# Inverse transform with copied contiguous weights and 128 moving columns, and layer norms with variances in four column groups

**Profiler page.** How to read it: one execution, slowest core, us unless ns; L and a number is a source line. 1 busy time by engine, 2 the same in 40 slices (tenths; PEclk the granted TensorE clock), 3 DMA queues, 4 the chain that set the end, 5 groups by cost and what they waited for, 6 DMA issues and landing times. The chain is left out here.

```text
span 3173.9 us, 61524 instructions
## 1 busy us (share of the span) xinstructions
PE 2934.6 (92%) x23047; PEld 2305.2 (73%) x23047; DVE 1920.9 (61%) x3796; ACT 1414.5 (45%) x3058; POOL 1065.2 (34%) x1109
## 2 busy tenths in 40 slices
PE   5999998599986989999999999998979998999699
PEld 4777776334443568888888888887868887887555
DVE  5566574678735346666666666664257766775465
ACT  2555555111133235555555555553246675666200
POOL 3455452079713045555555555552000000000000
PEclk9999999799988899999999999998689999999799
DMA  7988762000003333434344343443000000000000
GB/s 176 194 182 191 173 162 64 14 1 1 1 3 116 150 74 79 87 82 88 81 87 88 81 88 82 88 88 91 1 7 1 1 1 1 1 1 1 8 24 30
DMA packets 419407, 213.43 MB, mean 67 GB/s; under 512 B 326260, under 2 KB 398604, under 8 KB 417324
## 3 DMA queue, kind: packets, MB, share of 16 engines
q1 hardware_dynamic: 401248, 199.32, 27.2%
q10 hardware_dynamic: 17868, 10.19, 1.3%
HBM read 177.82 MB, written 52.89 MB: 73 GB/s over the span
## 5 line engine op out<-in xcount | busy, mean ns | idle before, releaser
L1750 DVE TENSOR_TENSOR sl_vl_slot<-sl_psV_slot,sl_vh_slot 128x512 fp32r<-128x512 f32 x1024 | 636.1, 684 | 380.9 <-ACT sl_vh_slot L1732 380.9
L1732 ACT ACTIVATE sl_vh_slot<-sl_psV_slot 128x512 fp32r<-128x512 f32 x1024 | 529.5, 605 | 512.1 <-PE sl_psV_slot L1687 510.7
L1705 PE MATMUL sl_psY_slot<-sl_vl_slot,sp_Mh_sp 64*128 64x512 f32 x2048 | 416.2, 389 | 0.8 <-DVE sl_vl_slot L1750 0.3
L1705 PE MATMUL sl_psY_slot<-sl_vh_slot,sp_Ml_sp 64*128 64x512 f32 x2048 | 413.6, 386 | 0.0
L1705 PE MATMUL sl_psY_slot<-sl_vh_slot,sp_Mh_sp 64*128 64x512 f32 x2048 | 413.4, 386 | 0.0
L1663 POOL TENSOR_TENSOR sl_fl_slot<-sl_f_slot,sl_fh_slot 128x512 fp32r<-128x512 f32 x256 | 336.7, 1315 | 20.4
L1661 POOL CAST sl_fh_slot<-sl_f_slot 128x512 fp32r<-128x512 f32 x256 | 166.4, 650 | 451.6 <-PE sl_psV_slot L1687 450.4
L2108 DVE TENSOR_TENSOR ca_ptl_ca<-ca_psT_ca,ca_pth_ca 128x512 fp32r<-128x512 f32 (+1 forms) x272 | 183.8, 676 | 167.4 <-ACT ca_pth_ca L2045 167.4
L2045 ACT ACTIVATE ca_pth_ca<-ca_psT_ca 128x512 fp32r<-128x512 f32 (+1 forms) x272 | 158.9, 584 | 182.6 <-PE ca_psO_ca L87 178.8
L1705 PEld LDWEIGHTS sl_psY_slot<-sl_vl_slot,sp_Mh_sp 64*128 64x128 f32 x2048 | 206.9, 184 | 38.9 <-issue 12.7
L1705 PEld LDWEIGHTS sl_psY_slot<-sl_vh_slot,sp_Mh_sp 64*128 64x128 f32 x2048 | 206.4, 184 | 26.0
(11 more groups left out here) (398 smaller groups left out, 6224.2 us busy)
## 6 DMA issues: line engine op xcount, KB each, us to landing
sl_f_slot<-filt_hat SPq DMA_DIRECT2D x1024, 64.0 KB, 2.2
na_v_na<-na_windows SPq DMA_DIRECT2D x128, 390.0 KB
na_windows<-na_values SPq DMA_DIRECT2D x160, 113.8 KB, 6.2
na_values<-na_vo_na ACTq DMA_DIRECT2D x32, 260.0 KB, 7.2
u_hat<-fw_o_fwd SPq DMA_DIRECT2D x8, 1024.0 KB, 3.8
sl_u_slot<-u_hat SPq DMA_DIRECT2D x128, 64.0 KB, 2.2
y_hat<-sl_y_slot SPq DMA_DIRECT2D x128, 64.0 KB, 1.8
X<-in_x SPq DMA_DIRECT2D x8, 512.0 KB, 7.8
```

The costliest lines, as they stand in the source:

```text
L1705: mm = e.matmul(psY[half][:, :], left[pl][rows, :], right[pr][rows], start=kc == 0 and k == 0 and x == 0 and z == 0, stop=kc == KC - 1 and ...
L1732: e.activation(v_out(0, n, q), bank(4 * n + q), ACT.Copy).then_inc(S["v_high"], 1)
L1750: e.tensor_tensor(v_out(1, n, q), bank(m), v_out(0, n, q), ALU.subtract).then_inc(S["v_split"], 1)
```

**Old kernel.**

| what | us |
|---|---|
| time, median of 3 runs (3196.85 to 3205.91) | 3201.64 |
| profiled execution: its time / span | 3175.69 / 3173.9 |
| TensorE busy in the span | 2934.6 (92%) |
| VectorE / ScalarE / GpSimd busy | 1920.9 / 1414.5 / 1065.2 |
| granted TensorE clock, mean | 0.952 |
| affine norm: first centring to last addition | 531.5 to 584.4 |
| norm before linear attention | 862.7 to 904.8 |
| norm beside the mixing weights | 968.4 to 1040.4 |
| inverse transform: first product to last addition | 2210.5 to 2267.7 |
| norm before causal attention | 2268.4 to 2311.1 |
| norm before the experts | 2926.4 to 2968.9 |

**Task.**

```python
def _ln_t(v, eps=1e-5):                      # per token, over the 128 channels
    m = jnp.mean(v, axis=-1, keepdims=True)
    s = jnp.var(v, axis=-1, keepdims=True)
    return (v - m) / jnp.sqrt(s + eps)
...
y = (y - mu) / jnp.sqrt(var + EPS) * ln_g + ln_b          # end of layer 0 (affine)
...
t = t + _L2_attn_ref(_ln_t(t), ...)                       # linear attention
t = t + _L2_ffn_ref(_ln_t(t), ...)                        # spectral convolution:
    Uf_p = jnp.fft.rfft(u, n=n, axis=1)
    U_plus = jnp.fft.irfft(Vf[None, :, :, None] * Uf_p[:, :, None, :], n=n, axis=1)[:, :sl]
    ...
    out = jnp.einsum('btkd,k,kde->bte', U_plus, s, Mpp)
t = t + _L3_attn_ref(_ln_t(t), ...)                       # causal attention
t = t + _L3_ffn_ref(_ln_t(t), ...)                        # experts
```

**Change tried.** The variance sums go to four column groups: the sums of 128-token block j of a chunk land in PSUM rows 32j to 32j+31, with 32 columns of weights in place of 128. The 16 chunks are split in four groups of four (`GC`), each with its own deviations, and spreading follows six chunks behind (`LAG`); beside the mixing weights there is one group of 16 and all spreading comes behind it. The reciprocals' high and low parts now share 128 rows through one operation with a sign per row (`second`). GpSimd computes its first two low parts before it waits for the last mix, and VectorE does all four mixes before the deviations.

In the inverse transform ScalarE (10 of 16 groups) and GpSimd (6) copy the weights of eight offsets into a contiguous tile `turned`; the 128x64 table is held twice side by side, and each product but the last of a group moves 128 columns, of which the second 64 are overwritten by the next product.

```diff
 def layer_norm_channels(...):
+    GC, LAG = (NC2, NC2) if beside else (4, 6)
+    NG = NC2 // GC
...
                 def variance(c):
-                    b, u = divmod(c, NCH)
+                    q, at = divmod(c, GC)
                     e.wait_ge(S["squared"], c + 1)
+                    if at == 0 and q >= 2:
+                        e.wait_ge(S["sd_done"], q - 1)
                     for j in range(TPC):
-                        t = u * TPC + j
-                        mm = e.matmul(psV[b][:, :], T["mean_row"][:, 127 - t:255 - t], sq[c % 3][:, j * 128:(j + 1) * 128],
-                                      start=(t == 0), stop=(t == NT - 1))
+                        mm = e.matmul(psV[q % 2][32 * j:32 * (j + 1), :], T["mean_row"][:, 15 - c:47 - c],
+                                      sq[c % 3][:, j * 128:(j + 1) * 128], start=(at == 0), stop=(at == GC - 1))
...
                     variance(c)
-                    if c >= NCH + 2:
-                        spread(c - NCH - 2)
-                for c in range(NCH - 2, NC2):
+                    if c >= LAG:
+                        spread(c - LAG)
+                for c in range(NC2 - LAG, NC2):
                     spread(c)
...
+                def deviation_rows(q):
+                    e.wait_ge(S["sd_done"], q + 1)
+                    e.reciprocal(rstd[q][:, :], sd[q][:, :]).then_inc(S["rstd_done"], 1)
+                    e.wait_ge(S["rstd_done"], q + 1)
+                    e.tensor_copy(high[q][:, :], rstd[q][:, :]).then_inc(S["rows_high"], 1)
+                    e.wait_ge(S["rows_high"], q + 1)
+                    e.scalar_tensor_tensor(rows[q][:, :], high[q][:, :], T["second"][:, 0:1], rstd[q][:, :], ALU.mult, ALU.add)\
+                        .then_inc(S["rows_done"], 1)
...
                 if beside:
...
-                    for i in range(3):
+                    for i in range(4):
                         beside.vector_mix(e, i)
...
+                for q in range(NG):
+                    deviation_rows(q)
+                    for c in range(q * GC, (q + 1) * GC):
+                        scale(c)
 class MixingWeights: def gpsimd(...):
         self.signs(e, 0)
+        self.low(e, 0, 0)
+        self.low(e, 0, 1)
         e.wait_ge(S["mix_done"], 5)
         self.signs(e, 1)
-        self.low(e, 0, 0)
-        self.low(e, 0, 1)
         self.low(e, 1, 0)
 def spectral_outputs(...):
-    EARLY, RB, NP = 8, CH // NB, 4
+    EARLY, RB, NP, NT = 8, CH // NB, 4, 4
+    by_pool = lambda n: n % 8 in (1, 4, 6)
...
+        def turn(n):
+            b, g = divmod(n, GROUPS)
+            return turned[n % NT][:, :, :].rearrange("c r e -> c e r"), \
+                y_in[b][:, :].rearrange("c (e r) -> c e r", r=R)[:, :, g * RB:(g + 1) * RB]
...
+            @block.scalar
+            def _(e):
+                for n in range(NG):
+                    if not by_pool(n):
+                        ready(e, n)
+                        dst, src = turn(n)
+                        e.activation(dst, src, ACT.Copy).then_inc(S["t_act"], 1)
...
-                        for i in range(RB):
-                            r = g * RB + i
-                            mm = e.matmul(ps[n % 4][:, i * NB:(i + 1) * NB], y_in[b][:, r:r + (C - 1) * R + 1:R], kept[:, :],
-                                          start=True, stop=True)
-                        mm.then_inc(S["i_in_psum"], 1)
+                    for i in range(RB):
+                        cols = 2 * NB if i + 1 < RB else NB
+                        mm = e.matmul(ps[n % 4][:, i * NB:i * NB + cols], turned[n % NT][:, i, :],
+                                      kept[:, :, :].rearrange("p z j -> p (z j)")[:, 0:cols], start=True, stop=True)
+                    mm.then_inc(S["i_in_psum"], 1)
```

More of the change, by code:

```diff
@@ L136, in _ @@
                     e.wait_ge(S["const_loaded"], 48)
[L137 to L142, removed]
                 for b in range(B):
@@ L611, in _ @@
                 op.then_inc(S["pick_done"], 1)
[L612 to L615, removed]
+                e.memset(T["mean_row"][:, :], 0.0).then_inc(S["mean_zero"], 1)
                 e.tensor_scalar(T["centre"][:, :], T["ident"][:, :], 1.0 / C, None, ALU.subtract)
-                e.tensor_tensor(T["pick_row"][:, :], T["ident"][:, 0:rows], T["ident"][:, rows:2 * rows], ALU.add)
+                e.wait_ge(S["mean_zero"], 1)
+                for at in (15, 31):
+                    e.memset(T["mean_row"][:, at:at + 1], 1.0 / C)
+                halves = T["ident"][:, :].rearrange("p (j z c) -> p z c j", j=TPC, z=2)
+                e.tensor_tensor(T["pick_row"][:, :].rearrange("p (c j) -> p c j", j=TPC), halves[:, 0, :, :], halves[:, 1, :, :], ALU.add)
+                e.tensor_reduce(T["second"][:, :], halves[:, 1, :, :], AX.XY, ALU.add).then_inc(S["mean_zero"], 1)
+                e.wait_ge(S["mean_zero"], 2)
+                e.tensor_scalar(T["second"][:, :], T["second"][:, :], -1.0, None, ALU.mult)
                 parts = T["ident"][:, :].rearrange("p (s h q) -> p s h q", s=2, h=HEADS)
@@ L708, in layer_norm_channels @@
 def layer_norm_channels(nc, T, src, dst, tag, affine=None, beside=None):
-    X, NT = T["X"], L // 128
+    X = T["X"]
     img = lambda c: src[:, c * CH:(c + 1) * CH]
@@ L717, in layer_norm_channels @@
         sq = [sb(f"ln_sq{i}", [128, CH]) for i in range(3)]
-        sd = [sb(f"ln_sd{b}", [NT, 128]) for b in range(B)]
-        rstd = [sb(f"ln_rstd{b}", [NT, 128]) for b in range(B)]
-        rows = [sb(f"ln_rows{b}", [128, 128], F32R) for b in range(B)]
+        sd, rstd = ([sb(f"ln_{n}{q}", [128, 128]) for q in range(NG)] for n in ("sd", "rstd"))
+        high, rows = ([sb(f"ln_{n}{q}", [128, 128], F32R) for q in range(NG)] for n in ("high", "rows"))
         zg = [sb(f"ln_zg{i}", [128, CH]) for i in range(2)] if affine else None
         psC = [pb(f"ln_psC{i}", [128, CH]) for i in range(3)]
-        psV = [pb(f"ln_psV{b}", [128, 128]) for b in range(B)]
+        psV = [pb(f"ln_psV{i}", [128, 128]) for i in range(2)]
         psR = [pb(f"ln_psR{i}", [128, CH]) for i in range(3)]
-        names = ["c_in_psum", "squared", "centred", "v_summed", "sd_done", "rstd_done", "rows_high",
-                 "rows_done", "r_in_psum", "scaled", "z_done"]
+        names = ["c_in_psum", "squared", "centred", "v_summed", "sd_done", "rstd_done",
+                 "rows_high", "rows_done", "r_in_psum", "scaled", "z_done"]
         S = Stage(nc, ctx, names + beside.names if beside else names)
@@ L745, in centre @@
                         e.wait_ge(S["centred"], c - 2)
-                    e.matmul(psC[c % 3][:, :], T["centre"][:, :], img(c), start=True, stop=True)\
-                        .then_inc(S["c_in_psum"], 1)
+                    e.matmul(psC[c % 3][:, :], T["centre"][:, :], img(c), start=True, stop=True).then_inc(S["c_in_psum"], 1)
                 def variance(c):
-                    b, u = divmod(c, NCH)
+                    q, at = divmod(c, GC)
                     e.wait_ge(S["squared"], c + 1)
+                    if at == 0 and q >= 2:
+                        e.wait_ge(S["sd_done"], q - 1)
                     for j in range(TPC):
-                        t = u * TPC + j
-                        mm = e.matmul(psV[b][:, :], T["mean_row"][:, 127 - t:255 - t], sq[c % 3][:, j * 128:(j + 1) * 128],
-                                      start=(t == 0), stop=(t == NT - 1))
+                        mm = e.matmul(psV[q % 2][32 * j:32 * (j + 1), :], T["mean_row"][:, 15 - c:47 - c],
+                                      sq[c % 3][:, j * 128:(j + 1) * 128], start=(at == 0), stop=(at == GC - 1))
                     mm.then_inc(S["v_summed"], 1)
                 def spread(c):
-                    b, u = divmod(c, NCH)
-                    e.wait_ge(S["rows_done"], b + 1)
+                    e.wait_ge(S["rows_done"], c // GC + 1)
                     if c >= 3:
@@ L763, in spread @@
                     for j in range(TPC):
-                        t = u * TPC + j
+                        t = c * TPC + j
                         mm = e.matmul(psR[c % 3][:, j * 128:(j + 1) * 128],
-                                      T["pick_row"][:, t:t + 1].to_broadcast([128, 128]), rows[b][:, :],
+                                      T["pick_row"][:, t:t + 1].to_broadcast([128, 128]), rows[c // GC][:, :],
                                       start=True, stop=True)
@@ L782, in _, with deviation @@
             def _(e):
+                def deviation(q):
+                    e.wait_ge(S["v_summed"], GC * (q + 1))
+                    e.activation(sd[q][:, :], psV[q % 2][:, :], ACT.Sqrt, bias=T["eps"][:, 0:1]).then_inc(S["sd_done"], 1)
                 if beside:
@@ L790, in _ @@
                     e.activation(centred(c), psC[c % 3][:, :], ACT.Copy).then_inc(S["centred"], 1)
[L791 to L794, removed]
+                    if c >= GC and c % GC == 0:
+                        deviation(c // GC - 1)
+                deviation(NG - 1)
```

(72 more changed lines are left out.)

2 lines of the change are left out of this document (1 added, 1 removed).

**Effect.** Change in run time: -1.1%.

The kernel after takes 3164.28 us (median of four, 3163.41 to 3166.2) against 3199.24 us (four runs of before): a ratio of 0.989, 95% interval 0.9878 to 0.9901, so 35 us faster. In a later session the same kernel took 3145.14 us against 3192.32 us, 0.986 (0.9841 to 0.9878), 47 us.

What follows compares the result with a forecast made beforehand. The prediction took TensorE as the limit in the inverse transform (by weight loads) and plain norms, VectorE in the affine norm. Gains of 22 + 24 + 9 + 11 = 66 us gave 3136 us, range 3112 to 3166.

Steps and rivals of the forecast that it cites:

- the inverse transform: Inverse transform: 128 moving columns and the full clock bring 256 instructions to 28 us, copies hidden; gain about 22 us.
- five norms: Three plain norms 24 us, the affine norm 9 us, the norm beside the mixing weights 11 us: 44 us together.
- Plain norms: Three plain norms: cheaper variance sums save 7 us, earlier spreading about 1 us net; 8 us each, 24 in all.
- The affine norm: Affine norm: bound by VectorE, which would start about 9 us sooner; gain 9 us.
- The norm beside the mixing weights: Norm beside the mixing weights: one pass of 16 scalings from about 1012 ends near 1029, not 1040.4; gain 11 us.
- eight sums in column groups: Variance sums in the norms: eight take 0.43 us like the heads' fold, saving about 0.45 us in each of 16 chunks.
- The feared other side: Norms at the lower clock, inverse at 0.50: plain norms need about 55 us of TensorE, kernel near 3240; slower: chance 0.04.

**Why the prediction was right in direction and half in size.**

The prediction was 3136 us, a gain of 66 us: 22 from the inverse transform and 44 from five norms. The kernel took 3164 us, a gain of 35 us, inside the range and near its upper edge.

**The main cause of the gain is the inverse transform.** With that change alone the kernel gained 23.6 us (3177.4 against 3201.0 us), and the stage fell from 57.2 to 34.4 us. The size was right; the reason was half of it, so the size was partly luck. The prediction read the weight loads as the limit, let 128 moving columns and the full clock that it hoped for halve the time, and counted the copies only as work to be hidden; yet without them nothing would have been gained. Moving 128 columns without the copies brought the clock to 1.00 and gained nothing: an instruction took 217 ns, as before. Copying without the wider stream left the clock at 0.50, at 213 ns. Both together take 111 ns. An instruction whose weights are loaded with a step of 64 elements takes about 217 ns at either clock, and one with contiguous weights 213 ns at 0.50 and 111 ns at 1.00; the load records alone are 312 and 313 ns with the step, 333 and 192 ns without. ScalarE's copy that writes with a step took 2.0 us, not the 1.0 us of a contiguous copy that the prediction used; ten of them still lie hidden behind 30.7 us of products. The first costs 2.4 us at the start; VectorE's doubled table, one half of which took 2.02 us beside GpSimd's first copy and 0.22 us with no copies, ends with it.

**The step that failed is the five norms: 44 us forecast, 14 measured** with the norms changed alone (3186.7 against 3201.0 us). Three terms were examined:

- *Plain norms, 8 us each forecast, 2.0 to 3.4 measured (2.5 between the means of several profiles).* The prediction added up TensorE's work and let the reciprocals of four groups cost nothing but the last. VectorE takes its work in order, and in the new code the next group's reciprocals stand behind all four scalings of the group before, though their deviations are ready 3.0 to 4.5 us earlier. TensorE, also in order, then stands at the next spread for 1.0, 1.9 and 2.3 us, with the next chunks' sums behind it. With only those reciprocals moved forward by two scalings the plain norms took 33.8 us, against 39.3 to 40.5 us; the forecast was about 34.5. This is the largest missing piece: 5.4 to 6.8 us in each of four norms. In the norm before causal attention 3.8 of its 5.4 us are TensorE's waits, and 1.6 are the clock, which had a mean of 0.87 with the waits and 0.93 with them shortened.
- *The affine norm, 9 us forecast, 3.9 measured.* VectorE did start earlier, 14.1 us after the first centring in place of 24.7, but with the same queue it stood idle for 8.4 us between its scalings, where it had for 5.5; with the reciprocals moved the norm gained another 6.8 us.
- *The norm beside the mixing weights, 11 us forecast, 5.7 measured.* The prediction let VectorE finish the mixes at its old pace. The change also moves two low parts of GpSimd into that time, and three VectorE additions took 9.8 us in place of 5.9 us, so that the scalings began 51.6 us after the first centring and not 43.6; beside GpSimd two short steps of the reciprocals also took 3.9 us in place of 0.6, as they had before the change, which the forecast left out. With GpSimd's old order alone put back the stage was 3.7 us shorter. VectorE's scalings, which read one input from PSUM, kept 0.69 us with GpSimd at work. The Trainium skill says in "GPSIMD Engine Reference", section "1. Specifications", that GpSimd shares its SBUF interfaces with VectorE and that they contend where VectorE has two SBUF inputs; the 9.8 us and the 0.69 us agree.

**A price that was missed, though the sum hid it:** eight sums in column groups do take 0.43 us as forecast, but a centring then holds TensorE for 1.06 us where it held it for 0.86 us before sums of the whole array, and the chunk fell by 0.34 us, not 0.45. With the sums of two chunks in a row, half as many changes, a pair of chunks took 2.49 us in place of 2.84. The Trainium skill says in "TensorEngine Tiling (Array Packing)", section "Key Properties", that a change of the tiling mode drains TensorE; the 0.35 us per pair agree.

The feared other side, norms at the low clock through more waits, came in part: the norm before causal attention had a mean clock of 0.87, before 0.89, but behind a wait of 1.9 us it had 0.53 in its last 10.7 us.

One thing about the base: the profile that the stages were read from had an attention part some 30 us shorter than a second profile of the same kernel (it ended at 531.5 and 563.0 us). It shifts the whole span, not the stages that were summed, and the forecast was rightly counted from the timed median.

With the reciprocals moved and GpSimd's order put back, the kernel took 3116.0 us against 3192.3 us on the same chip, 0.9766 (0.9749 to 0.9782), where the change as given had 0.9859: 29 us more.

**What to carry to other kernels.**

When work is cut into more groups, follow each group's result through the queue of the engine that makes it: a result placed behind the consumers of the group before makes every engine that waits in order pay for it, and moving it forward by two operations was worth as much here as the faster operation itself. Where a stage sits at a low clock and also reads with a step, try the two halves alone before crediting either; here each alone was worth nothing. Work that is moved into GpSimd's idle time can cost the VectorE that sets the pace: here three additions took 9.8 us in place of 5.9.

**What the runs showed of the hardware that was not expected.**

- Weights read with a step of 256 bytes took about 217 ns for an instruction at a granted clock of 0.50 and at 1.00 alike; contiguous ones 213 and 111 ns. The Trainium skill, "SBUF — State Buffer", section "Door 1: The DMA port swizzle (why `[64,N]` ≈ `[32,N]`)", says that each access that crosses into a new 16-byte line pays a penalty; the loads at a clock of 1.00 agree, as do ScalarE's copies of 128x1024, which wrote with a step of 512 bytes and took 2.0 us in place of 1.0. At 0.50 the step cost no more than 5 ns.
- With 64 columns behind each load the clock stayed at 0.50 through a stage of 56 us, of which TensorE was busy for 54.9; with 128 columns it rose to 1.00 in the first 6 us and stayed there to the end of the stage, with contiguous weights and with a step.
- Going from products of the whole array to column groups and back costs 0.20 us on the way in and about 0.15 us on the way out: a centring lasts 1.06 us before sums in column groups and 0.86 us before sums of the whole array, and sums of two chunks in a row take 0.58 us, of one 0.36.
- A VectorE operation with both inputs in SBUF lasts longer beside GpSimd: three additions of 128x1024 took 3.9 us alone and 5.9 to 9.8 us beside it, and a 128x64 product 2.02 us in place of 0.22; scalings with one input in PSUM kept 0.69 us.
- The same attention code ended between 542 and 563 us in twelve profiles on three chips, at 558 to 563 on one and at 542 to 554 on the two others; the first profiles of before and after had 531.5 and 559.5 us. What sets it is open.
